# Ends of batches in a fused four-layer kernel: where memory weights are turned and copied, and where the sum is added

## What was changed

PE's `memory_values` is cut in two. The turn, now `turn_memory`, is called behind `values` of the batch's last head and ahead of `scores` and `keys`; it gains a wait for the copy of the weights just turned, which `values` has also waited for. The products with `Um` stay at the end of the round. ACT's `memory_copies` moves ahead of `count` and `first_tally`, right behind `value_copy`. DVE's `take_sum` moves from ahead of `flip` to behind the MAX8 passes, ahead of `read_hits`. No instruction is added or taken away.

```diff
--- before.py
+++ after.py
@@ -406,13 +406,17 @@
                 pe.wait_ge(sem("pick_ready"), g + 1)
                 mm(hits_in, ones_w[:, 0:1], pick[:, :, :], start=True, stop=True).then_inc(sem("hits_ready"), 1)
 
-            def memory_values(b):
+            def turn_memory(b):
 
                 pe.wait_ge(sem("mem_ready"), H * (b + 1))
+                pe.wait_ge(sem("pt_copied"), H * (b + 1))
                 for i in range(2):
                     for t in range(TT):
                         last = nc.tensor.transpose(bFGI[:, i * T + t * P:i * T + t * P + P], mem_w[:, t, 8 * i:8 * i + 8, :], ident[:, :])
                 last.then_inc(sem("memT_done"), 1)
+
+            def memory_values(b):
+
                 pe.wait_ge(sem("memT_copied"), b + 1)
                 for i in range(2):
                     last = mm(bH[:, :], Um[:, i, :], memT[:, i, :], start=False, stop=i == 1)
@@ -431,6 +435,8 @@
                     projected(g)
                 if 0 <= g - 1:
                     values(g - 1)
+                if g and g % H == 0:
+                    turn_memory(g // H - 1)
                 if 0 <= g + 3 < HEADS:
                     scores(g + 3)
                 if g + 4 < HEADS:
@@ -635,12 +641,12 @@
                     weigh(g + 1)
                 if 0 <= g < HEADS:
                     value_copy(g)
+                if g > 0 and g % H == 0:
+                    memory_copies(g // H - 1)
                 if 0 <= g + 1 < HEADS:
                     count(g + 1)
                 if 0 <= g + 2 < HEADS:
                     first_tally(g + 2)
-                if g > 0 and g % H == 0:
-                    memory_copies(g // H - 1)
 
             squares(3, (B - 1,))
             diagonals(3)
@@ -887,12 +893,12 @@
 
             for g in range(-2, HEADS):
                 there, coming = 0 <= g, g + 2 < HEADS
-                if g > H and g % H == 1:
-                    take_sum(g // H - 1)
                 if there:
                     flip(g)
                     nearest(g, (3, 2))
                     nearest(g, (1, 0))
+                    if g > H and g % H == 1:
+                        take_sum(g // H - 1)
                     read_hits(g)
                 if coming:
                     free_for_fetch(g + 2)
```

## The computation

```python
q, k, v = split_heads(x @ Wq), split_heads(x @ Wk), split_heads(x @ Wv)
k = concatenate([mem_k, k]); v = concatenate([mem_v, v])      # 16 memory rows ahead of 512
dots = einsum('bhij,hk->bkij', einsum('bhid,bhjd->bhij', q, k) * scale, pre_proj)
dots = where(causal, neg, dots)                               # later tokens hidden
vk = top_k(dots, 64)[0][..., -1:]
attn = softmax(where(dots < vk, neg, dots))
attn = einsum('bhij,hk->bkij', attn, post_proj)
out = einsum('bhij,bhjd->bhid', attn, v)                      # memory columns and token columns
x = x + merge_heads(out) @ Wo + bo
```

## Baseline

| what | before |
|---|---|
| median of 3 runs | 1109.37 us (1109.3 to 1110.75) |
| the profiled execution | 1110.47 us |
| its span in the trace | 1108.8 us |
| mean granted TensorE clock | 0.951 of full speed |
| PE busy | 958.9 us (86%) |
| DVE busy | 887.2 us (80%) |
| ACT busy | 746.1 us (67%) |
| POOL busy | 554.5 us (50%) |
| chain that ended last | DVE 53%, PE 25%, issue 10%, ACT 7% |

### One profiled run, no edit

One profiled execution on the slowest core, in us unless ns is written; L12 is line 12 of the kernel. 1 busy time (PEld: TensorE's weight loads), 2 busy tenths in 40 slices (PEclk: granted clock), 3 DMA queues, 4 the chain that ended last, 5 costly groups with the idle time before them and its releaser, 6 DMA issues.

```text
span 1108.8 us, 16210 instructions
## 1 busy us (share of the span) xinstructions
PE 958.9 (86%) x4177; PEld 595.4 (54%) x4177; DVE 887.2 (80%) x2862; ACT 746.1 (67%) x1947; POOL 554.5 (50%) x1183
## 2 busy tenths in 40 slices
PE   8749678769999898999998999978989777999998
PEld 4234335426666666666666666655656555533333
DVE  5958687549999998999998999988999994354444
ACT  5022112369999998999998999977999793412221
POOL 5907551026767775767666676754666561000000
PEclk9968889889999999999999999989999998799999
DMA  7000000000000000000000000000000000000000
GB/s 233 1 0 1 0 0 1 1 0 2 1 2 2 2 1 1 1 2 1 2 2 1 2 1 2 2 1 1 2 1 2 1 2 1 1 0 10 9 10 10
DMA packets 5533, 8.81 MB, mean 8 GB/s; under 512 B 1632, under 2 KB 3232, under 8 KB 5280
## 3 DMA queue, kind: packets, MB, share of 16 engines
q1 hardware_dynamic: 5408, 7.51, 2.0%
HBM read 6.46 MB, written 1.05 MB: 7 GB/s over the span
## 4 chain that ended last, share of the span: by engine, by line
DVE 53%; PE 25%; issue 10%; ACT 7%; POOL 2%; DVEq 1%; POOLq 1%; ACTq 1%; DMA 0%
DVE Ex L863 11%; DVE top L814 7%; DVE mixed L808 6%; DVE Sx L777 4%; DVE unread L795 3%; DVE yk L886 2%; PE bA L462 2%; PE bBC L462 2%; DVE away L802 2%; PE bBC L463 2%; PE bH L481 2%; PE bFGI L481 2%; PE bFGI L463 2%; PE bFGI L386 2%; ACT unread L584 1%
## 5 line engine op out<-in xcount | busy, mean ns | idle before, releaser
L1073 POOL TENSOR_TENSOR mixed<-Sx,nthr 128x528 f32<-128x528 f32 (+3 forms) x256 | 185.5, 757 | 11.6 <-issue 11.6
L386 PEld LDWEIGHTS bFGI<-spread,Ex 128*128 128x128 f32 x1280 | 155.1, 199 | 65.4 <-POOL spread L1092 63.3
L400 PE MATMUL bH<-turned 128*128 128x512 f32 (+3 forms) x512 | 153.1, 442 | 36.6 <-ACT turned L611 36.3
L386 PE MATMUL bFGI<-spread,Ex 128*128 128x128 f32 x1280 | 164.9, 286 | 22.1 <-POOL spread L1092 22.0
L584 ACT ACTIVATE unread<-Sx,nthr 128x144 bf16<-128x144 f32 (+3 forms) x256 | 144.0, 564 | 23.8 <-POOL nthr L1054 19.8
L400 PEld LDWEIGHTS bH<-turned 128*128 128x128 f32 x512 | 92.0, 189 | 97.0 <-issue 76.7
L592 ACT ACTIVATE unread<-Sx,nthr 128x144 bf16<-128x144 f32 (+3 forms) x256 | 143.4, 566 | 0.0
L863 DVE SCALAR_TENSOR_TENSOR Ex<-mixed,yk,Ex 128x144 f32<-128x144 f32 (+3 forms) x256 | 139.1, 596 | 1.7 <-ACT Ex L603 1.0
L603 ACT ACTIVATE Ex<-Sx,nmax 128x144 f32<-128x144 f32 (+3 forms) x256 | 125.5, 563 | 0.0
L814 DVE MAX8 top<-mixed 128x8 f32<-128x528 f32 (+3 forms) x256 | 110.8, 493 | 0.0
L1092 POOL TENSOR_TENSOR spread<-ident,rinv 128x512 f32<-128x512 f32 x64 | 66.6, 1041 | 87.5 <-DVE rinv L866 87.5
(11 more groups left out here) (282 smaller groups left out, 1886.7 us busy)
## 6 DMA issues: line engine op xcount, KB each, us to landing
xr<-in_xT SPq DMA_DIRECT2D x4, 256.0 KB, 3.6
w_s<-in_w12T SPq DMA_DIRECT2D x1, 1024.0 KB, 6.4
outT<-xc SPq DMA_DIRECT2D x4, 256.0 KB, 2.0
wq_s<-in_WqT SPq DMA_DIRECT2D x1, 512.0 KB, 3.9
wk_s<-in_WkT SPq DMA_DIRECT2D x1, 512.0 KB, 4.4
wv_s<-in_WvT SPq DMA_DIRECT2D x1, 512.0 KB, 4.3
wo_s<-in_Wo SPq DMA_DIRECT2D x1, 512.0 KB, 4.7
w_s<-in_w3T SPq DMA_DIRECT2D x1, 512.0 KB, 6.9
```

The costliest lines, as they stand in the source:

```text
L386: last = mm(bFGI[:, k * P:k * P + P], Ex[g % 2][:, t, a:a + P], spread[:, t, :], start=True, stop=True)
L400: last = mm(bH[:, jt * P:T], u[:, jt, :], PT[:, at:at + n], start=h + jt == 0, stop=False)
L1073: Gp.tensor_tensor(y[ph][t], Sx[ph][:, t, 0:NT[t]], nthr[ph][1][:, t:t + 1].broadcast_to((P, NT[t])), ALU.add).then_inc(sem("y_ready"), 1)
```

## A guess before measuring

The heads were taken as bound by DVE (VectorE), idle 12.8 us at three batch ends. Gains of 2.4 + 2.4 + 3.0, rounded down to about 7.5 us, gave 1109.4 - 7.5 = 1101.9 us, between 1099.0 and 1106.0.

## Measured

The kernel now needs 0.59% less time.

| what | before | changed |
|---|---|---|
| median of 12 runs | 1109.34 us (1102.63 to 1111.33) | 1101.16 us (1099.54 to 1105.01) |
| the profiled execution's span | 1108.8 us | 1101.1 us |
| mean granted TensorE clock | 0.951 | 0.956 |
| PE, DVE, ACT, POOL busy | 958.9, 887.2, 746.1, 554.5 us | 955.0, 889.4, 746.3, 555.8 us |

The changed kernel is faster: the ratio of the times is 0.9941, with a 95% interval of 0.9923 to 0.9959, which is 6.5 us (4.5 to 8.5) of 1109.34.

What follows compares the result with a forecast made beforehand.

Steps and rivals of the forecast that it cites:

- VectorE's wait is only partly winnable: Ends of batches: 12.8 us idle is the most winnable; at the first end 2.4 us remain of 2.9.
- a wait of 1.7 us for the count: First end: ACT's count slips some 2.4 us, so DVE starts the flip 1.7 us after it is free, 3.6 earlier.
- ACT's later work ... shouldn't fall behind: First end: ACT's later work arrives just as PE's next turn ends, no slip expected; 2.4 us gain remains.
- the forecast of 2.4 us for this end: First end: hits there at 425.2 instead of 427.63, so 2.4 us remain of the flip's 2.9.
- The third end: Third batch end: a repeated search makes DVE late, hiding the count's slip; estimated gain 3 us.
- The path to the other side: Rounds after each end: ACT lacks slack, 2.4 us slips return as flip waits, time near 1111; slower given 0.02.

## Review

### Why the prediction was right, and which of its steps were off

The prediction was 1101.9 us (1099 to 1106), worked out as 7.5 us off the waits at three ends of batches inside the head loop. Measured were 1101.16 us and a ratio of 0.9941, 6.5 us (4.5 to 8.5).

**The cause.** At the end of each batch but the last, VectorE stood still until TensorE had multiplied the memory weights, 12.8 us at the three ends inside the loop over heads. The gain is this wait hidden, and it has two parts: VectorE searches the next head while it would have waited, and TensorE no longer idles for ScalarE's (ACT's) copy ahead of the products. Adding the sum behind the next head's MAX8 passes alone took 2.8 us off the three ends; turning and copying earlier alone took 4.7 us; both together took 6.9 us (2.21, 2.24 and 2.45). Two traces of each kernel repeat this within 0.13 us at each end, and the loop from the first flip to the last (the flip is VectorE's first step of a head's round) went from 673.3 and 674.3 us to 667.3 and 666.4.

**That it is not 12.8 us.** The prediction said that VectorE's wait is only partly winnable, since TensorE's queue (products, next head's turning, then the row sums that tell the hits, which VectorE reads behind its MAX8 passes) moves up by just its own idle time. This was right, and the runs show it: with the sum moved alone VectorE waited 0.9 us for the products and 1.7 us for the hits. With the whole change but ACT's copy put back behind its count, the flip lost its 1.46 us wait for the count, and VectorE waited 1.68 us for the hits instead; the first two ends took 42.82 and 43.16 us against 42.81 and 43.15. In the changed kernel's chain of waits every step from the values to the hits of that round is TensorE's.

**The first end, term by term.** The prediction put the flip 3.6 us earlier behind a wait of 1.7 us for the count; it came 3.8 us earlier behind 1.46. It put `found`, the small TensorE product that tells the hits, 1.1 us earlier and the hits 2.4 us earlier; they came 1.67 and 3.0 us earlier (17.18 to 15.51 and 18.82 to 15.82 us after the flip of head 16). The mis-sized term is TensorE's: its products ended 1.4 us earlier, not 1.1, and `found` no longer waited 0.2 us for its input.

**The step that failed: "ACT's later work ... shouldn't fall behind", and so all that is won at the hits stays won.** Of the 3.0 us at the hits 2.2 were left three heads on. That the forecast of 2.4 us for this end lies so near is therefore partly luck: it put the gain at the hits 0.6 us too small and the 0.8 us given back behind them at nothing. From the hits to the next flip the round took 6.48 us against 6.05, and the round after that 10.26 against 9.90. In the timelines of that next part, the final bit flip of the threshold, `yk`, an instruction on 4 elements per partition, took 0.69 us in the changed kernel (first fence) and 0.15 before (second fence):

```profile
428.23 2.97 POOL L1079 TENSOR_TENSOR mixed<-Sx,nthr 128x528 f32<-128x528 f32 x4 [0.18 <-issue]
428.62 0.69 DVE L892 TENSOR_TENSOR yk<-vk,flips 128x4 int32<-128x4 int32 x1
```

```profile
426.65 2.86 POOL L1073 TENSOR_TENSOR mixed<-Sx,nthr 128x528 f32<-128x528 f32 x4 [0.18 <-issue]
...
428.07 0.50 DVE L876 TENSOR_TENSOR picked_top<-pick,top 128x32 f32<-128x32 f32 x1
...
429.44 0.15 DVE L886 TENSOR_TENSOR yk<-vk,flips 128x4 int32<-128x4 int32 x1
```

It was issued while POOL's first and longest addition (528 elements, 1.07 us) ran, and ended with it at 429.3. Before, POOL had started 0.98 us ahead of VectorE's reading of the hits, here it starts 1.16 us behind it; the collision of before fell on `picked_top` (0.50 us, 0.21 in the changed kernel) instead. From start to start `yk` cost 0.55 us more, a masking pass 0.16 more and `picked_top` 0.29 less, which together is the first give-back. POOL starts these additions behind ACT's tally, which the copy and ACT's wait for the turn push back. So part of the give-back does come from ACT's slip, but through POOL's place in time and not through a wait for the count. With the copy put back behind the count the first of the two give-backs is gone (6.09 us from the hits to the flip), and the hits come 0.41 us later, which cancels it. The second give-back, 0.36 us in the next round with a `yk` of 0.80 us against 0.45, goes with the moved sum: the three kernels that have it took 10.24 to 10.26 us for that round with a `yk` of 0.79 or 0.80, and the one with the turn and the copy alone 9.90 with 0.45, as before. POOL's first addition began 4.92 to 4.94 us after that round's flip in the three and 4.58 in the other two, and `yk` ended with it each time; why POOL comes 0.35 us later no run isolates. Over the three ends the hits came 9.2 us earlier and 6.9 stayed, and the 64 `yk` of the loop took 38.0 us against 35.9. The Trainium skill, in "SBUF — State Buffer", section "Who interferes with whom", says that a VectorE instruction with two SBUF inputs contends with a GpSimd (POOL) instruction that reads SBUF, that the ports they share are an exclusive lock, and that the order of issue decides which of the two is blocked. The trace agrees: the later `yk` ended with POOL's addition, at up to 0.80 us, and the one of the repeated search, with POOL idle, took 0.16.

**The third end.** The prediction estimated 3 us there, on the ground that a repeated search (VectorE searches one head a second time) makes it late and hides the slip of the count. The slip was hidden (the flip waited for nothing) and the hits came 3.2 us earlier, but 0.7 of it went back before the next flip, where `picked_top` took 0.88 us against 0.50 and `yk` 0.51 against 0.15. So the end gave 2.45 us, and in another way than the first two: there the early turn alone gave 2.60 us and the moved sum alone 0.18. Before, the copy stood in ACT's queue behind a tally whose threshold had to wait for the repeated search, TensorE idled 3.88 us, and its granted clock fell to 0.50 (the lower of its two levels, 1.2 GHz) for the products. The kernel before at the third end, its timeline and then its granted clock (stretch, length, busy us of PE, granted clock, DMA share, GB/s):

```profile
763.31 0.63 ACT L576 ACTIVATE unread<-Sx,cf 128x400 bf16<-128x400 f32 x1 [3.64 <-POOL cf L1043]
...
764.65 1.00 ACT L623 ACTIVATE turned<-bFGI 128x1024 f32<-128x1024 f32 x1
...
765.71 3.38 PE L418 MATMUL bH<-turned,Um 128*128 128x512 f32 x4 [3.88 <-ACT turned L623]
```

```profile
766.00:767.00 1.00, 1.00 (x2) 0.50 0.00 0
```

With the copy ahead of the tally the products took 1.88 us, and counted from the flip of head 48 they started 4.05 us earlier and ended 5.55 us earlier. TensorE now waits 2.66 us behind them, for POOL's `spread`, ahead of the next head's turning. In this trace the clock stayed at 1.00 there; in the second trace of the changed kernel it fell to 0.50 and the turning took 3.98 us, and yet the end took 47.00 us: the hits came 0.5 us later, and `picked_top` took 0.32 us instead of 0.88. So the gain of this end does not hang on the clock behind the products. The turning in the first trace and its clock (busy us of PE, PEld, DVE, ACT and POOL), then both in the second (busy us of PE alone):

```profile
764.11 2.50 PE L386 MATMUL bFGI<-spread,Ex 128*128 128x128 f32 x20 [2.66 <-POOL spread L1098]
```

```profile
764.00:766.00 2.00, 1.89 (x16) 1.89 (x17) 1.93 (x7) 1.04 (x5) 1.53 (x7) 1.00 0.00 0
```

```profile
761.37 3.98 PE L386 MATMUL bFGI<-spread,Ex 128*128 128x128 f32 x20 [2.65 <-POOL spread L1098]
```

```profile
763.00:764.00 1.00, 1.00 (x7) 0.50 0.00 0
```

With the copy put back this end alone lost 1.37 us. Products and turning took 6.07 us in that run, at the lower clock behind an idle wait of 3.87 us, against 4.38; how much of the loss is the clock's and how much the copy's no run separates.

**The path to the other side**, that ACT has no slack and the gain comes back as waits for the count, did not open. (Its own sum gives 1110.3 us and not 1111: 1101.9, three times 2.4 and three times 0.4.) The flip waited for the count 4.8 us in all against 1.5 before, 1.5 and 1.6 us of it at the first two ends, and the run with the copy put back behind the count shows that those waits cost nothing there.

**Medians against the loop.** The medians differ by 8.2 us, more than the loop. The stage behind the loop took 190.0 and 185.1 us in two traces of the kernel before and 185.9 and 189.8 in two of the changed one, so a single pair of traces can be off by 5 us there either way; the 6.9 us of the loop lie inside the interval of the ratio.

### What to carry to other kernels

When one engine waits for a rare job of another, the wait is winnable only down to the next thing that it needs from the same queue: write down the order of that queue up to the next result, and price the change by it. Here 12.8 us of waiting gave 9.2 at the next result and 6.9 in the end, as small VectorE instructions then ran into POOL's additions. A copy that TensorE waits for belongs ahead of any work in its engine's queue that may wait for something else; where nothing is late its place cost nothing either way (0.01 us), and at the one late end it was worth 1.4 us, perhaps in part through TensorE's clock, which fell behind the longer idle wait.

### What the runs showed of the hardware

- A VectorE `tensor_tensor` of 4 elements per partition with both inputs in SBUF took 0.15 to 0.80 us in the changed kernel (64 of them 38.0 us, a mean of 594 ns) according to what POOL was doing; its line is one of the dearer small ones of the kernel and its cost depends on when it is issued.
- The rounds of the heads repeat between executions to about 0.1 us over long stretches (163.21 to 163.33 us for the first 16 heads in seven traces of five kernels), though not all of them (heads 36 to 48 took 128.13 us in two traces and 128.58 to 128.68 in five), while the stages around them moved by 2 to 5 us. Comparing stretches from mark to mark resolved what the median of 12 runs could not.
- After an idle wait of 3.88 us in the kernel before, TensorE's granted clock was 0.50, with products of 3.38 us instead of 1.98. After one of 2.65 or 2.66 us it stayed at 1.00 in one trace of the changed kernel and fell to 0.50 in the other and in the trace with the turn and the copy moved alone, where the turning took 3.98 and 3.37 us instead of 2.50. In both of these it was still 1.00 when TensorE resumed and fell within two microseconds of that, so one trace does not tell what such a wait costs.
